# Sorting edges by column counts on TensorE, with the edge MLP running beside the sort and the node table

### Which function is being tuned?

```python
mu = jnp.mean(x, axis=-1, keepdims=True)
var = jnp.mean((x - mu) ** 2, axis=-1, keepdims=True)
xn = (x - mu) * jax.lax.rsqrt(var + EPS) * ln_w + ln_b
w_phys = (jax.nn.silu(rbf @ w1 + b1) @ w2 + b2) * cutoff[:, None]
msg_phys = xn[col] * w_phys
Q = (xn @ wq + bq).reshape(n, NH, HD)
K = (xn @ wk + bk).reshape(n, NH, HD)
V = (xn @ wv + bv).reshape(n, NH, HD)
...
combined = msg_phys + gate * msg_attn
aggr = jax.ops.segment_sum(combined, row, num_segments=n)
return x + aggr @ wo + bo
```

### What was edited?

The edge MLP starts as soon as its first features and weights are there. In its first quad TensorE counts the edges of each column and tile with 25 accumulated bf16 products. VectorE makes first slots of each column and tile from one scan of these counts. Then, four tiles to a quad, TensorE makes each edge's slot by two bf16 products, and VectorE takes it with a predicated copy; this replaces 25 scans, 25 multiply-adds and 23 additions. Slots now run by column and then by partition, where they ran by partition and then by column. The row norms follow in quads 8 to 21, and from quad 24 on each third quad carries one node tile: transposes in one quad, K and V in the next, Q in the one after. All of these products share one PSUM bank, and the feature transposes use one bank where they used two. The affine and residual operations go from GpSimd to VectorE. GpSimd's scatter reads the slots without a copy made for it, waits for all slots at the start, is unrolled, and keeps its bounds in registers. The diff, cut to its core:

```diff
+            for half in range(2):
+                sp.dma_start(w1_sb[half * RBF:(half + 1) * RBF, :], w1[:, :]).then_inc(s("mw_in"), 16)
+            sp.dma_start(rbf[:, 0, :, :], edge_attr_64[0:P * COLS, :].rearrange("(p j) n -> p j n", j=COLS)).then_inc(
+                s("rbf_in0"), 16)
+            with nc.allow_non_contiguous_dma(reason="256 values, once"):
+                sp.dma_start(b1_sb[:, :], b1.rearrange("(c p) -> p c", p=P)).then_inc(s("mw_in"), 16)
+            sp.dma_start(w2_sb[:, :, :], chunks(w2)).then_inc(s("mw_in"), 16)
+            sp.dma_start(b2_bc[:, :], row_bc(b2, H)).then_inc(s("mw_in"), 16)
+            sp.dma_start(rbf[:, 1, :, :], edge_attr_64[P * COLS:2 * P * COLS, :].rearrange(
+                "(p j) n -> p j n", j=COLS)).then_inc(s("rbf_in1"), 16)
...
+            sp.wait_ge(s("zg_ready"), 1)
+            for t in range(NT):
+                zero_pads(t)
...
+            for q in range(QUADS):
+                if q % 4 == 1 and 2 <= q // 4 + 1 < NBLK:
+                    load_rbf(q // 4 + 1)
+                if tile_at(q, 4) is not None:
+                    store_kvx(tile_at(q, 4))
...
+            slots_end, row_n, row_last = pool.to_reg(NS - 1), pool.to_reg(N), pool.to_reg(N - 1)
+            for q in range(QUADS):
+                pool.wait_ge(s("rows_cut"), q + 1)
                 alone(pool)
                 for c in range(4):
                     pool.indirect_dma_start(
-                        rec_dram[:, :], bass.IndirectOffsetOnAxis(ap=idxA[:, st.slot(8), c:c + 1], axis=0),
-                        recA[:, st.slot(8), c, :], None, bounds_check=NS - 1, oob_is_err=False).then_inc(
-                            s(f"scattered{st.slot(8)}"), 16)
-            run(pool, QUADS, 8, 2, scatter)
+                        rec_dram[:, :], bass.IndirectOffsetOnAxis(ap=pos_i[:, 4 * q + c:4 * q + c + 1], axis=0),
+                        recA[:, q % 8, c, :], None, bounds_check=slots_end, oob_is_err=False).then_inc(
+                            s(f"scattered{q % 8}"), 16)
...
+                return row_n if st.first(ring) else row_last
...
+                if 0 <= n < QUADS:
...
                     ins.then_inc(s("rows_cut"), 1)
-            run(act, QUADS, 8, 2, mlp)
+                if q == NORM_AT + 1:
+                    sqrts(1)
+                if q == H_AT:
+                    act.wait_ge(s("nmr"), 1)
+                if H_AT <= q < H_AT + 5:
+                    for i in range(5 * (q - H_AT), 5 * (q - H_AT) + 5):
+                        relu_h(i)
+                if q == H_AT + 6:
+                    sqrts(2)
+                if q == NODE_AT - 2:
+                    act.wait_ge(s("nmr"), 2)
+                    act.wait_ge(s("pos_ready"), 1)
+                if tile_at(q, -2) is not None:
+                    norm(tile_at(q, -2))
...
+            def count():
...
+                dve.wait_ge(s("cnt_mm"), 1)
+                link(dve.tensor_tensor_scan(before[0:NT, 1:CC + 1], ps[0:NT, 5, 0:CC], pos_f[0:NT, :], 0.0, ALU.add,
+                                            ALU.max))
+                total = before[0:NT, CC:CC + 1]
+                dve.tensor_scalar(diag[0:NT, :], ident[0:NT, 0:NT], total, None, ALU.mult).then_inc(s("cnt_ready"), 1)
+                link(dve.tensor_scalar(own_i[0:NT, :], total, float(GE - 1), None, ALU.add))
+                link(dve.tensor_single_scalar(own_i[0:NT, :], own_i[0:NT, :], 8, ALU.arith_shift_right))
+                dve.tensor_copy(own_ch[0:NT, :], own_i[0:NT, :]).then_inc(s("cnt_ready"), 1)
+            def first_slots():
+                dve.wait_ge(s("cnt_mm"), 2)
+                link(dve.tensor_scalar(own_off[0:NT, :], ps[0:NT, 7, 490:491], float(GE), None, ALU.mult))
+                link(dve.tensor_scalar(base[0:NT, :], before[0:NT, 0:CC], own_off[0:NT, 0:1], None, ALU.add))
+                link(dve.tensor_copy(pieces[0:NT, :], base[0:NT, :]))
+                dve.tensor_tensor(pieces[32:32 + NT, :], base[0:NT, :], pieces[0:NT, :], ALU.subtract).then_inc(
+                    s("cnt_ready"), 1)
...
             def slots_of(b):
-                return step(dve.scalar_tensor_tensor(rank[:, b, :], rank[:, b, :], off[:, b:b + 1], oh[:, b, :],
-                                                     ALU.add, ALU.mult))
-            def own_chunks():
...
+            def positions():
+                dve.wait_ge(s("slot_steps"), NT)
+                dve.scalar_tensor_tensor(pos_i[:, :], pos_f[:, :], 0.0, tile_f[:, :], ALU.add, ALU.add).then_inc(
+                    s("pos_ready"), 1)
...
+            def affine(i):
+                xn = kvx_st[:, i % 4, 2 * H:3 * H]
+                dve.wait_ge(s("xn_norm"), i + 1)
+                dve.tensor_tensor(xn, xn, lnw_bc[:, :], ALU.mult).then_inc(s("xn_w"), 1)
+                dve.tensor_tensor(xs[:, i, :], xs[:, i, :], hq[:, i, :], ALU.add).then_inc(s("xh"), 1)
+                dve.wait_ge(s("xn_w"), i + 1)
+                dve.tensor_tensor(xn, xn, lnb_bc[:, :], ALU.add).then_inc(s("xn_ready"), 1)
                 dve.wait_ge(s("xh"), i + 1)
-                dve.tensor_tensor(tile(hq, i), ps[:, 3 + r, 0:H], bqkv[:, 2 * H:3 * H], ALU.add).then_inc(
-                    s("q_ready"), 1)
...
+            def evict(i, part):
+                dve.wait_ge(s("qkv_mm"), 2 * i + part + 1)
+                to, c = (hq[:, i, :], slice(2 * H, 3 * H)) if part else (kvx_st[:, i % 4, 0:2 * H], slice(0, 2 * H))
+                dve.tensor_tensor(to, ps[:, 7, 0:c.stop - c.start], bqkv[:, c], ALU.add).then_inc(
+                    s("qkv_out"), 1)
...
-            dve.wait_ge(s("meta_in"), 4)
-            run(dve, QUADS, 8, 2, mlp)
-            dve.memset(acc0[:, :, :], 0.0).then_inc(s("acc0_zero"), 1)
+                    if slot_tile(q, 2 + t) is not None:
+                        slots_of(slot_tile(q, 2 + t))
+                if slot_tile(q, 3) is None and slot_tile(q, 0) is not None:
+                    positions()
+                if q == GT_AT - 1:
+                    tiles_ended()
+                if q == GT_AT + 1:
+                    tile_table()
+                if q == STATS_AT:
+                    dve.wait_ge(s("x_in"), 32)
+                if STATS_AT <= q < STATS_AT + 3:
+                    for i in range(9 * (q - STATS_AT), min(9 * (q - STATS_AT) + 9, NT)):
+                        row_stats(xs, i)
+                if q == NORM_AT:
+                    aggregate(1)
+                    variances()
+                if q == NORM_AT + 2:
+                    rstds(1)
+                if H_AT + 1 <= q < H_AT + 6:
+                    for i in range(5 * (q - H_AT - 1), 5 * (q - H_AT - 1) + 5):
+                        dve.wait_ge(s("h_ready"), i + 1)
+                        row_stats(hq, i)
+                if q == H_AT + 5:
+                    aggregate(2)
+                    variances()
+                if q == H_AT + 7:
+                    rstds(2)
+                if q == NODE_AT - 1:
+                    dve.wait_ge(s("w_in"), 16 * 14)
+                if tile_at(q, -1) is not None:
+                    affine(tile_at(q, -1))
+                if q == ACC0_AT:
+                    dve.memset(acc0[:, :, :], 0.0).then_inc(s("acc0_zero"), 1)
             for r in range(8):
...
+            def count():
+                pe.wait_ge(s("slot_set"), 3)
+                pe.wait_ge(s("oh"), 1)
+                for b in range(NT):
+                    ins = pe.matmul(ps[0:NT, 5, 0:CC], one_col[:, NT - 1 - b:2 * NT - 1 - b], oh[:, b, :],
+                                    start=b == 0, stop=b == NT - 1)
+                ins.then_inc(s("cnt_mm"), 1)
...
+            def slots_of(b):
+                if b == 0:
+                    pe.wait_ge(s("cnt_ready"), 4)
+                else:
+                    pe.wait_ge(s("slot_steps"), b)
+                pe.matmul(ps[:, 7, 0:CC], upper_b[:, :], oh[:, b, :], start=True, stop=False)
+                pe.matmul(ps[:, 7, 0:CC], both[0:32 + NT, b:b + 1].to_broadcast([32 + NT, P]),
+                          pieces[0:32 + NT, :], start=False, stop=True).then_inc(s("slot_mm"), 1)
...
+            for q in range(QUADS + 2):
+                if q < QUADS:
+                    feature_transposes(q)
+                if q == 0:
+                    count()
+                    chunks_before()
+                if slot_tile(q, 0) is not None:
+                    slots_of(slot_tile(q, 0))
+                if 1 <= q <= QUADS:
+                    hidden(q - 1)
+                if slot_tile(q, 1) is not None:
+                    slots_of(slot_tile(q, 1))
+                for t in range(2):
+                    if q >= 2:
+                        rows_of(q - 2, t)
+                    if slot_tile(q, 2 + t) is not None:
+                        slots_of(slot_tile(q, 2 + t))
+                if q == GT_AT:
+                    pe.wait_ge(s("cnt_ready"), 5)
+                    pe.wait_ge(s("slot_steps"), NT)
```

(205 more changed lines are left out.)

269 lines of the change are left out of this document (66 added, 203 removed).

### What does the profiler show before the change?

One profiled execution on the slowest core, in us unless ns is written; L12 is line 12 of the kernel. 1 busy time (PEld: TensorE's weight loads), 2 busy tenths in 40 slices (PEclk: granted clock), 3 DMA queues, 4 the chain that ended last, 5 costly groups with the idle time before them and its releaser, 6 DMA issues.

```text
span 2368.0 us, 44546 instructions
## 1 busy us (share of the span) xinstructions
PE 1942.9 (82%) x9766; PEld 1418.9 (60%) x9767; DVE 1809.6 (76%) x4313; ACT 1484.2 (63%) x5321; POOL 1480.6 (63%) x1468
## 2 busy tenths in 40 slices
PE   0889999999938988889898999856777787878774
PEld 0457777777726777777776777633444454545442
DVE  7873333333339998999999999785999998999987
ACT  2236666666637777777777777447666666666660
POOL 3737777777777666666666656137666666666660
PEclk9999999999969999999999999986998988898997
DMA  8343333333339888988888885024344333333311
GB/s 239 123 183 133 131 130 132 131 130 132 122 135 328 292 298 292 299 289 300 301 290 301 303 286 169 3 69 132 102 109 107 107 103 102 107 108 101 107 36 54
DMA packets 162160, 403.34 MB, mean 170 GB/s; under 512 B 46887, under 2 KB 59099, under 8 KB 162108
## 3 DMA queue, kind: packets, MB, share of 16 engines
q0 software_dynamic: 79360, 276.09, 36.1%
q1 hardware_dynamic: 82748, 126.67, 17.0%
HBM read 343.89 MB, written 84.72 MB: 181 GB/s over the span
## 4 chain that ended last, share of the span: by engine, by line
PE 31%; DVE 29%; issue 16%; DMA 9%; POOL 6%; DVEq 4%; ACT 3%; SPq 0%; ACTq 0%; POOLq 0%
PE ps L1449 12%; DMA arena<-sorted_edges 6%; DVE gmx L1291 5%; POOL sorted_edges L573 4%; PE ps L1435 4%; PE ps L1482 3%; PE ps L1485 3%; DVE arena L1323 3%; DVE sc L1134 2%; PE ps L1497 2%; DVE arena L1120 2%; DVE work L1286 2%; DVEq L337 2%; PE ps L1607 2%; DVE arena L1127 2%
## 5 line engine op out<-in xcount | busy, mean ns | idle before, releaser
L642 POOL DMA_INDIRECT arena<-node_row,idxC x464 | 485.5, 1046 | 234.4 <-issue 133.1
L573 POOL DMA_INDIRECT sorted_edges<-work,idxA x416 | 404.9, 973 | 145.8 <-issue 143.1
L1091 DVE TENSOR_TENSOR work<-ps,b_bc 128x512 f32<-128x512 f32 x208 | 143.8, 691 | 322.2 <-PE ps L1449 322.2
L1449 PE MATMUL ps<-w_sb,arena 128*128 128x256 f32 x1664 | 386.7, 386 | 0.0
L1607 PE MATMUL ps<-arena,hq 128*128 128x260 f32 x928 | 281.6, 431 | 91.6 <-DVE work L1286 88.1
L1449 PEld LDWEIGHTS ps<-w_sb,arena 128*128 128x128 f32 x1664 | 307.7, 190 | 71.8 <-issue 33.8
L597 POOL DMA_INDIRECT work<-node_kvx,idxB x232 | 247.0, 1065 | 147.9 <-issue 50.9
L597 POOL DMA_INDIRECT arena<-node_kvx,idxB x232 | 246.0, 1060 | 146.1 <-issue 56.0
L712 ACT ACTIVATE work<-work 128x256 f32<-128x256 f32 x416 | 188.7, 500 | 194.1 <-DVE work L1091 194.0
L1291 DVE TENSOR_REDUCE gmx<-ps 128x4 f32<-128x1024 f32 x232 | 282.8, 1219 | 28.7 <-PE ps L1582 28.6
L1482 PE MATMUL ps<-arena,work 128*128 128x256 f32 x928 | 254.8, 398 | 57.9 <-issue 37.6
(11 more groups left out here) (206 smaller groups left out, 3858.7 us busy)
## 6 DMA issues: line engine op xcount, KB each, us to landing
arena<-sorted_edges SPq DMA_DIRECT2D x232, 260.0 KB, 4.7
work<-sorted_rows SPq DMA_DIRECT2D x58, 256.0 KB, 3.6
arena<-in_edge_attr SPq DMA_DIRECT2D x25, 512.0 KB
node_kvx<-arena SPq DMA_DIRECT2D x24, 384.0 KB, 2.3
arena<-node_row,idxC POOLq DMA_INDIRECT x464, 3.3
sorted_edges<-work,idxA POOLq DMA_INDIRECT x416, 2.4
sorted_edges<-arena SPq DMA_DIRECT2D x25, 260.0 KB
sorted_edges<-arena SPq DMA_DIRECT2D x1, 6240.0 KB
```

The lines of the kernel that those rows point to most:

```text
L573: pool.indirect_dma_start(rec_dram[:, :], bass.IndirectOffsetOnAxis(ap=idxA[:, st.slot(8), c:c + 1], axis=0), recA[:, st.slot(8), c, :], N ...
L642: pool.indirect_dma_start(row1_g[:, st.slot(16), j, :], None, row1_dram[:, :], bass.IndirectOffsetOnAxis(ap=idxC[:, batch(st).slot(4), st. ...
L1449: ins = pe.matmul(ps[:, 5 + t, half * H:(half + 1) * H], hidT[:, r, m, half, t * P:(t + 1) * P], w2_sb[:, m, :], start=m == 0, stop=m == 1)
```

### What were the times without the change?

| what | value |
|---|---|
| time, median of 3 runs | 2374.6 us (2372.0 to 2375.01) |
| the profiled execution's own time | 2369.76 us |
| its span | 2368.0 us |
| PE busy | 1942.9 us (82%) |
| DVE busy | 1809.6 us (76%) |
| ACT busy | 1484.2 us (63%) |
| POOL busy | 1480.6 us (63%) |

### Did it help?

Run time went down by 2.3%.

| | before | changed kernel |
|---|---|---|
| median, same chip | 2374.81 us (2372.0 to 2387.89, 4 runs) | 2324.68 us (2320.2 to 2329.26, 4 runs) |
| ratio | | 0.9771, 95% interval 0.975 to 0.9792 |
| span of the profiled execution | 2368.0 us | 2319.9 us |
| first load of sorted rows, which starts layer 0 | 697.4 us | 649.0 us |
| what follows that load | 1670.6 us | 1670.9 us |

The kernel is 50 us faster. The last two lines hold nearly all of it: layer 0 starts 48.4 us earlier, what follows takes as long as before, and the spans of the two profiled executions differ by 48.1 us.

A forecast was written before the change was run, and what follows sets the result against it. The prediction took TensorE's work to become the limit ahead of layer 0, ending the stage near 687 us, 10 us earlier. With perhaps 8 us of extras, 18 us off 2374.6 us gave 2356 us, between 2322 and 2382 us.

The forecast's parts named there:

- what bounds the stage before and after: Stage ahead of layer 0: GpSimd's scatters end it before the change, at 697 us; TensorE's work becomes the limit after.
- three terms of TensorE's sum: Parts of TensorE's forecast work ahead of layer 0, 633 us from 46 us on, done at about 679 us.
- Start: Begin of the edge MLP's quad 1, put near 46 us from the time for loads, one-hot rows and counts.
- Node tiles: TensorE's node-tile work among the MLP quads: 74 us for projections and an estimated 11 us for their transposes.
- Slot products and stalls: TensorE's added work among the quads: about 20 us of slot products, 15 us of stalls in quads with slots and norms.
- the tail of scatters behind TensorE: End of the stage: the last quad's eviction and four scatters add about 8 us, to near 687 us.
- 8 us of extras: Cheaper issue on GpSimd and TensorE's shorter idle before layer 0, where its clock fell to 0.60: perhaps 8 us more.
- The risk that was named: Shared PSUM banks for projections and transposes: 0.5 us more per 104 quads, 52 us later, about 2409 us; slower 0.17.

### Why the direction was right and the size wrong

**The cause of the measured 50 us.** Before, GpSimd's 416 scatters, 1.28 us each, could start only at 165 us, behind the sort and the node table, and ended the stage at 697 us. Now they start at 86 us, the node table's work fills the MLP, and the next layer starts 48.4 us earlier, at 649.0 us instead of 697.4 us; everything behind takes the same 1671 us. Scattering thus starts 78 us earlier but ends only 48 us earlier, because it now waits for rows. With half of the MLP's second product left out (143 to 164 us of TensorE's busy time) the kernel before stayed at 2375.5 us (0.9991), but the changed kernel went from 2325.2 to 2285.8 us: the limit had been GpSimd and is now TensorE.

**Right: what bounds the stage before and after.** The prediction said that scatters end the stage before the change and that TensorE's work, laid end to end, ends it after. Both halves are shown by that pair of runs: in the kernel before, less work on TensorE gained nothing and the scatters still ran back to back from 167.0 to 698.1 us.

**Wrong: three terms of TensorE's sum.** The prediction forecast 18 us, 10 of them from an earlier end of this stage; 50 us were measured, 48 of them from there. It put the end of TensorE's work at 679 us, by 46 us of start, 513 us of MLP, 85 us of node tiles, 20 us of slot products and 15 us of stalls. It ended at 637.5 us, 41 us earlier. The order of the steps was right, and their sizes were not:

- Start. The second quad was estimated to begin at 46 us. Its first transpose ran at 29.6 us. The 25 count products took 6 us (21.3 to 27.3 us), and the chain of operations behind them 1.8 us up to TensorE's next product, a scan of 1.0 us and four operations on 25 partitions that take 0.13 to 0.23 us each. The estimate was 16 us too late.
- Node tiles. Between 83.7 and 629.2 us TensorE goes through 96 quads: 545.5 us, less 96 x 4.93 = 473.3 us, leaves 72.2 us for 25 tiles, 2.9 us a tile. The prediction took 85 us, 3.4 us a tile, by adding up busy times (48.5 + 25.7 + 11). These count the overlap of each group's end with the start of the next. The kernel before has the true spacing where its tiles run back to back; these are the transposes of one tile and of the next, 2.80 us apart:

```profile
65.60 0.27 PE L1358 MATMUL ps<-ident,arena 128*128 128x128 f32 x1
68.40 0.27 PE L1358 MATMUL ps<-ident,arena 128*128 128x128 f32 x1
```

  This term was 13 us too much.
- Slot products and stalls. 20 and 15 us were foreseen. The seven quads with slots took 53.8 us, 19.3 us above plain MLP quads, with the slot products, 5.7 us of waits for VectorE and a low granted clock (0.55 from 30 to 40 us) in them, and the products of the last two quads behind the last whole quad added 3.3 us. Behind them, in the quads with norms, TensorE lost 0.2 us up to 200 us. So the two terms together were 12 us too large.

These three, 41 us in all, are why the stage ended at 649 and not at 687 us; against them, the tail of scatters behind TensorE took 11 us and not 8. All three errors had the same sign and added up. The time of 2324.7 us lies just inside the low end of the forecast range of 2322 to 2382 us, but the forecast gain of 18 us was little more than a third of the measured one.

**Wrong, the other way: 8 us of extras.** Cheaper issue on GpSimd and a shorter idle time of TensorE ahead of the next layer were to bring 8 us more. A scatter kept its 1.28 to 1.30 us. With the scatters' bounds as numbers instead of registers the stage ended at 651.0 us, against 651.4 us. TensorE's granted clock still read 0.60 between 640 and 650 us and 0.55 in the 10 us behind. What follows the stage took as long as before. Nothing was gained there.

**The risk that was named, and what kept it away.** The prediction's strongest way to the other side was that waits on one shared PSUM bank add 52 us. They did not: TensorE's matmuls waited 1.0 us for other engines from 190 to 600 us. With the steps of each node tile put into one quad instead of three, the kernel took 2401.3 us, more than before the change. TensorE then waits 1.8 us for ScalarE's copy and 0.8 us for VectorE's eviction in every tile, some 64 us for 25 tiles. So the risk was real, and the order of the work, which the prediction did not weigh, decided it.

**Missed: moving the node rows' affine work off GpSimd carries half of the gain.** This work scales and shifts the normed node rows and adds the residual; the prediction gave the move no price. Put back on GpSimd between the scatters, its three operations for each of 25 tiles take 55.8 us there, GpSimd has about 30 us to spare, and the kernel takes 2351.6 us instead of 2325.2 us. VectorE does each of them in 0.41 to 0.42 us, GpSimd in 0.74 to 0.75 us in this run and in 0.90 to 0.97 us in the kernel before. The Trainium skill, in "GPSIMD Engine Reference", section 4.1, puts GpSimd at about half of VectorE's speed for elementwise operations with two inputs; the traces agree, with 1.8 to 2.3 times.

### What carries over to other kernels?

When work is moved beside other work, write down each engine's own total for the stage and the time at which it can start: here 86 + 532 us for GpSimd against 30 + 608 us for TensorE gave 618 and 638 us for a stage that ended at 649 us, and the engine with the later sum is the only one whose savings count. Spread the steps of an interleaved piece so that each engine meets its input a full period after it was made; the same work in one period cost 76 us. Where terms of a sum are taken from busy times, check them against the distance between two starts: here 2.8 us a tile stood behind a sum of 3.4.

A head start is worth no more than the ring of buffers behind it. With the slots made two quads later, TensorE's head start was used up by a wait of 4.2 us for a free row buffer and 2.8 us for VectorE, and its granted clock read 0.83 in the 40 us around these waits. With the slots made one quad later TensorE waited 1.5 us for other engines between 80 and 200 us, and the kernel took 2315.6 us, against 2322.2 us. A load needed early must not queue behind stores that nobody waits for yet: a block of features issued behind them kept TensorE waiting for 9.5 us.

### What did the runs show of the hardware that was not expected?

- A write of 128x880 fp32 on GpSimd between scatters, with a wait for its end, cost about 1.4 us: it took 0.86 us, and the next scatter began 0.85 us behind it, where 0.30 us stand between two scatters.
- Short gaps in TensorE's work came with a lower granted clock. The changed kernel read 0.55 between 30 and 40 us behind a gap of 1.8 us. With the slots from the next quad on and the offset products behind the first MLP products, the longest gap between 27 and 40 us was 0.5 us, and the clock read 1.00 there.
- GpSimd's elementwise operations of 128x256 fp32 took 0.74 to 0.75 us between scatters and 0.90 to 0.97 us in the kernel before, for the same shapes. Why they differ was not tried.
- The issue of one row of 2 KB took SyncE 13 us, right behind the issue of 6240 KB of zeros; in the kernel before it took 10.2 us in the same place. That it waited for the zeros to drain is likely and was not tried:

```profile
22.21 2.55 SPq L428
24.80 12.99 SPq L431
38.44 0.68 SPq L437
```

This is the chain of waits of the version with the slots two quads later and the features loaded as in the changed kernel; L428 issues the zeros and L431 the short row.
